# Three orders of work per engine (fill, loop, drain), other stages for the MLP, and gamma taken into the values, in a two-layer attention, MoE and MLP kernel

## The diff under test

Each engine gets three lists: `fill` for iterations 0 to 7, `body` for 8 to 15 (14 and 15 in the loop, before 12 to 15), and `drain` for 16 to 45, in which the MLP's calls stand among the attention's. Its stages are now counted from iteration 0, and several differ by one from the earlier ones plus 16. Which unit is first or last in its group, and hence which one carries a wait, is now worked out for each batch. The product with gamma leaves VectorE (`rzg1_`); GpSimd multiplies the values by it as it places them (`place_v1`). The one-off operations (sums of the weights, statistics of x, loads) get places of their own in the lists. ScalarE's and GpSimd's lists change in the same manner as those shown. In the diff, the calls of `fill` and of `drain` that the diff shows for TensorE are complete; before, `scores1(t, odd, 7)` stood ahead of `pv0(t, odd, 1)` and `scores1_t(t, odd, 2)`.

```diff
-LOAD_V1 = 7
+LOAD_V1 = 6
...
+S0_UNITS = S0, ((2, 3, 0, 1), (2, 3, 0, 1), (3, 2, 1, 0))
...
+S1T_UNITS = S1T, ((1, 4, 0, 3, 2, 5, 7, 6), (1, 6, 4, 0, 3, 2, 7, 5), (1, 6, 4, 0, 3, 2, 7, 5))
+PV0_UNITS = PV0, ((1, 3, 2, 0), (1, 2, 3, 0), (1, 2, 0, 3))
+PV1_UNITS = PV1, ((3, 1, 2, 0), (1, 0, 3, 2), (1, 0, 3, 2))
...
-U_BANK = (("pv0_1", PV0[1]), ("pv1_11", PV1[3]))
-
-STATS3 = 0
-MV3 = 1
-RMS = 3
-XN = 2
-AMAX_IN = 2
-KEEP_AMAX_IN = 3
-SCALE_IN = 3
-DEQUANT_IN = 5
-ROUND_IN = 5
-QUANT_IN = 5
...
-ADD_OUTPUT = 12
-GELU = (10, 9)
+U_BANK = (("pv0", 3), ("pv1", 8))
+
+STATS3 = 16
+MV3 = 16
+RMS = 17
+XN = 17
+AMAX_IN = 18
+KEEP_AMAX_IN = 19
+SCALE_IN = 18
+DEQUANT_IN = 20
+ROUND_IN = 20
+QUANT_IN = 20
...
+SCALE_OUTPUT = 30
+ADD_OUTPUT = 29
+GELU = (26, 25)
...
-LOOP = (12, NB)
+LOOP = (14, NB)
+FILL = 8
+END = NB + 30
...
+        def iterations(engine, fill, body, drain):
+            held.clear()
+            for t in range(0, FILL):
+                fill(t, t % 2)
+            for t in range(FILL, LOOP[0]):
                 body(t, t % 2)
             with engine.Fori(0, (LOOP[1] - LOOP[0]) // 2) as turn:
                 body(turn * 2 + LOOP[0], LOOP[0] % 2)
                 body(turn * 2 + (LOOP[0] + 1), (LOOP[0] + 1) % 2)
-            held.clear()
-            u = 0
-            for t in range(LOOP[1], NB + LAST_STAGE):
-                body(t, t % 2)
-                for _ in range(MLP_RATE if t >= MLP_START else 0):
-                    mlp(u)
-                    u = u + 1
-            for u in range(u, NB + MLP_LAST_STAGE):
-                mlp(u)
+            for order, banks in ((S_BANKS, 2), (ST_BANKS, 2), (T_BANK, 1), (U_BANK, 1), (UT_BANK, 1)):
+                for n in range(banks):
+                    user, stage = [u for m, u in enumerate(order) if m % banks == n][-1]
+                    held[(order[0][0], n)] = ((freed[user], NB - stage),)
+            for t in range(LOOP[1], END):
+                drain(t, t % 2)
 
         def claim(engine, bank):
 
...
                     pool.wait_ge(prepared, V1_ONES)
+                    pool.wait_ge(weights_in, 6 * 16)
                 pool.wait_ge(v1_landed, b * 16 + 16)
                 pool.wait_ge(pv1_done, b * 4)
-                cast(v1[:, :, 0:DH], v1_in[:, odd, :].rearrange("p (h d) -> p h d", d=DH)).then_inc(v1_placed, 1)
+                plain(pool)
+                pool.tensor_scalar(v1[:, :, 0:DH], v1_in[:, odd, :].rearrange("p (h d) -> p h d", d=DH), attn_gamma_all[:, 0:1],
+                                   1.0, ALU.mult, ALU.mult).then_inc(v1_placed, 1)
...
-            def rzg1_(t):
-                b = at(t, RZG1)
-                if b is None:
-                    return
-                dve.wait_ge(rz1_done, b + 1)
-                dve.tensor_scalar(rzg1[:, :], rz1[:, :], attn_gamma_all[:, 0:1], None, ALU.mult).then_inc(rzg1_done, 1)
-
...
-            def body(t, odd):
-                pv1(t, 0, 0)
+            def fill(t, odd):
+                pv1(t, 1, 1)
                 pv1(t, 0, 1)
                 scores1(t, odd, 6)
+                turn_u0(t)
+                scores1_t(t, odd, 1)
+                scores1(t, odd, 0)
+                scores1(t, odd, 2)
+                scores1_t(t, odd, 4)
+                turn_gated(t)
+                scores0_t(t, odd, 1)
+                scores1(t, odd, 1)
+                pv1(t, 1, 0)
+                scores1_t(t, odd, 0)
+                scores0_t(t, odd, 2)
+                scores1(t, odd, 3)
+                turn_q0(t)
+                scores1(t, odd, 7)
+                scores1_t(t, odd, 3)
+                turn_back(t)
+                turn_u1(t)
+                pv0(t, odd, 1)
+                scores1(t, odd, 4)
+                lora(t)
+                scores0_t(t, odd, 0)
+                scores0(t, odd, 2)
+                scores0(t, odd, 3)
+                turn_max1(t)
+                scores0_t(t, odd, 3)
+                turn_xh1(t)
+                scores0(t, odd, 0)
+                scores0(t, odd, 1)
+                ff(t)
+                pv0(t, odd, 3)
+                turn_max0(t)
+                pv1(t, 0, 0)
+                scores1_t(t, odd, 2)
+                scores1_t(t, odd, 5)
+                scores1_t(t, odd, 7)
+                pv0(t, odd, 2)
+                pv0(t, odd, 0)
+                scores1(t, odd, 5)
+                scores1_t(t, odd, 6)
+
+            def body(t, odd):
+                scores1(t, odd, 6)
+                pv1(t, 0, 1)
+                pv1(t, 0, 0)
                 scores1_t(t, odd, 1)
                 turn_u0(t)
                 scores1_t(t, odd, 6)
...
                 turn_q0(t)
                 scores1_t(t, odd, 3)
                 scores1(t, odd, 7)
+                scores1_t(t, odd, 2)
                 pv0(t, odd, 1)
-                scores1_t(t, odd, 2)
                 scores1(t, odd, 4)
                 lora(t)
                 scores0_t(t, odd, 0)
                 scores0(t, odd, 2)
+                pv0(t, odd, 2)
                 scores0(t, odd, 3)
                 turn_max1(t)
                 scores0_t(t, odd, 3)
-                pv0(t, odd, 2)
                 scores0(t, odd, 0)
                 turn_xh1(t)
                 scores0(t, odd, 1)
+                pv0(t, odd, 3)
                 pv0(t, odd, 0)
-                pv0(t, odd, 3)
                 ff(t)
+                turn_max0(t)
+                scores1(t, odd, 5)
                 pv1(t, 1, 1)
-                turn_max0(t)
-                pv1(t, 1, 0)
-                scores1(t, odd, 5)
...
+            def drain(t, odd):
+                pv1(t, 0, 1)
+                pv1(t, 0, 0)
+                scores1(t, odd, 6)
+                scores1_t(t, odd, 1)
+                turn_u0(t)
+                scores1_t(t, odd, 6)
+                turn_back(t)
+                scores1(t, odd, 2)
+                scores1_t(t, odd, 4)
+                scores1(t, odd, 0)
+                scores1_t(t, odd, 0)
+                turn_gated(t)
+                scores0_t(t, odd, 1)
+                scores1(t, odd, 1)
+                scores0_t(t, odd, 2)
+                turn_u1(t)
+                scores1(t, odd, 3)
+                scores1_t(t, odd, 3)
+                turn_q0(t)
+                turn_in(t)
+                scores1_t(t, odd, 2)
+                scores1(t, odd, 7)
+                pv0(t, odd, 1)
+                scores1(t, odd, 4)
+                scores0_t(t, odd, 0)
+                pv0(t, odd, 2)
+                down(t)
+                lora(t)
+                scores0(t, odd, 3)
+                scores0(t, odd, 2)
+                turn_max1(t)
+                scores0_t(t, odd, 3)
+                scores0(t, odd, 1)
+                turn_xh1(t)
+                pv0(t, odd, 0)
+                turn_hid(t)
+                scores0(t, odd, 0)
+                pv0(t, odd, 3)
+                ff(t)
+                pv1(t, 1, 1)
+                up(t)
+                pv1(t, 1, 0)
+                turn_max0(t)
+                scores1(t, odd, 5)
+                scores1_t(t, odd, 7)
+                scores1_t(t, odd, 5)
+
+            iterations(pe, fill, body, drain)
...
+            def fill(t, odd):
...
+                maxima1(t, 7)
+                maxima1(t, 4)
+                if t == 6:
+                    weight_sum(0)
+                moe_out(t)
+                split_max1(t)
+                a1_(t)
+                split_max1_low(t)
+                stats2_(t)
+                if t == 4:
+                    stats0_group(4)
+                maxima0(t, 2)
+                maxima0(t, 3)
+                mv2_(t)
+                maxima0(t, 0)
+                rz1_(t)
+                maxima0(t, 1)
+                split_max0(t)
+                split_max0_low(t)
...
+            def drain(t, odd):
+                xn_(t)
+                logits_(t)
+                top_(t)
+                stats3_(t)
...
+                split_max1_low(t)
+                moe_out(t)
+                maxima0(t, 3)
+                amax_in(t)
+                stats2_(t)
+                maxima0(t, 2)
+                rz1_(t)
+                maxima0(t, 1)
+                mv2_(t)
+                mv3_(t)
+                maxima0(t, 0)
+                a1_(t)
+                split_max0(t)
+                amax_hid(t)
+                copy_hid(t)
+                scale_in(t)
+                quant_hid(t)
+                split_max0_low(t)
+                quant_in(t)
...
+            def drain(t, odd):
+                load_kv(t, odd)
+                store_q0(t)
+                rows1(t, odd)
+                load_v1(t, odd)
+                store_k(t)
+                rows0(t, odd)
+                load_q0(t, odd)
+                store_q1(t)
+                load_k0(t, odd)
+                load_q1(t, odd)
+                load_k1(t, odd)
+                store_out(t)
 
```

(123 more changed lines are left out.)

442 lines of the change are left out of this document (248 added, 194 removed).

## The computation

```
x = x + xattn0(layernorm(x), ctx, ctx)             # 16 heads of 16, causal, over the 128 rows of ctx
x = x + ffn0(layernorm(x))                         # x @ base_w.T + base_b, plus the LoRA experts of the 2 top of 8
x = x + gamma * xattn1(layernorm(x), ctx, ctx)     # 8 heads: q, k, v of (128, 256) cut along the 128, keys along the 256
x = x + ffn1(x)                                    # rms_norm, 8 bit activations, ternary w1 (1024x256), exact gelu, then w2

def bit_linear(x, w):
    xq = clip(round(x * 127 / max|x|), -128, 127) / scale   # max over each row
    wq = clip(round(w / mean|w|), -1, 1) * mean|w|
    return einsum('bsi,oi->bso', xq, wq)
```

## Baseline

| | |
|---|---|
| median of 3 runs | 428.55 us (428.48 to 428.59) |
| the profiled execution | 429.06 us, span 427.3 us |
| TensorE (PE) busy | 321.2 us, 75% of the span |
| VectorE (DVE) busy | 318.1 us, 74% |
| ScalarE (ACT) busy | 266.7 us, 62% |
| GpSimd (POOL) busy | 231.5 us, 54% |
| TensorE busy by stretches of 20 us, from 0 to 400 us | 2.05, 6.33, 12.46, 14.49, 12.14, 16.47, 19.56, 17.23, 18.94, 19.63, 19.27, 18.70, 19.49, 20.00, 17.96, 13.62, 13.76, 16.12, 11.94, 12.86 |

### One profiled run, no edit

One profiled execution on the slowest core, in us unless ns is written; L12 is line 12 of the kernel. 1 busy time (PEld: TensorE's weight loads), 2 busy tenths in 40 slices (PEclk: granted clock), 3 DMA queues, 4 the chain that ended last, 5 costly groups with the idle time before them and its releaser, 6 DMA issues.

```text
span 427.3 us, 10040 instructions
## 1 busy us (share of the span) xinstructions
PE 321.2 (75%) x3010; PEld 198.2 (46%) x3010; DVE 318.1 (74%) x854; ACT 266.7 (62%) x501; POOL 231.5 (54%) x449
## 2 busy tenths in 40 slices
PE   0034296596799899999999999998858567756784
PEld 0023164264465565655665666664334334334453
DVE  6142344558989889998978989998676356999993
ACT  2123154263576798877777777686455247988993
POOL 6165266845748647676866765233513102667654
PEclk9999778886979999999999999999687588899999
DMA  3645865965538647667667667622342200001111
GB/s 98 204 112 162 240 172 151 268 189 145 156 84 240 185 113 212 171 192 211 167 194 205 170 196 186 152 79 74 90 97 68 58 13 2 0 28 37 39 37 63
DMA packets 73134, 56.16 MB, mean 131 GB/s; under 512 B 5376, under 2 KB 62592, under 8 KB 73088
## 3 DMA queue, kind: packets, MB, share of 16 engines
q1 hardware_dynamic: 68896, 50.87, 43.9%
q10 hardware_dynamic: 4192, 4.73, 4.1%
HBM read 36.45 MB, written 18.87 MB: 129 GB/s over the span
## 4 chain that ended last, share of the span: by engine, by line
PE 35%; DVE 23%; DMA 15%; issue 11%; SPq 10%; POOL 3%; ACT 2%; ACTq 0%; POOLq 0%; DVEq 0%
DMA q<-max_t 8%; DVE max L1590 6%; PE ps_st L1084 5%; PE ps_s L1069 5%; PE ps_u L1114 5%; DVE amax L1973 3%; PE ps_st L1051 3%; SPq L613 3%; PE ps_ff L1184 3%; DMA q_parts<-q_t 3%; PE ps_st L1055 3%; PE ps_u L1098 2%; SPq L614 2%; DVE hq_t L2010 2%; PE ps_t L1212 2%
## 5 line engine op out<-in xcount | busy, mean ns | idle before, releaser
L1590 DVE TENSOR_REDUCE max<-ps_s 128x2 f32<-128x512 f32 (+1 forms) x192 | 126.3, 681 | 60.5 <-PE ps_s L1037 35.6
L1349 ACT ACTIVATE p<-ps_st 128x512 f32<-128x512 f32 x128 | 72.4, 596 | 23.7 <-PE ps_st L1084 22.2
L1069 PE MATMUL ps_s<-k,q 96*128 96x256 bf16 x256 | 52.7, 291 | 15.3 <-issue 9.4
L1339 ACT ACTIVATE p<-ps_st 128x512 f32<-128x512 f32 x64 | 38.2, 597 | 36.0 <-PE ps_st L1055 35.2
L1084 PE MATMUL ps_st<-q,k 98*128 98x256 bf16 x256 | 50.5, 297 | 6.2 <-ACT p L1349 2.8
L1051 PE MATMUL ps_st<-mask_k,ident_bf 128*128 128x512 bf16 x64 | 27.8, 435 | 19.2 <-DMA q<-max_t 19.2
L895 POOL TENSOR_SCALAR var<-mv 128x1 f32<-128x1 f32 x32 | 7.2, 225 | 62.9 <-DVE mv L1679 43.4
L1114 PE MATMUL ps_u<-p,v 128*32 128x256 f32 x512 | 38.0, 416 | 1.7 <-issue 1.7
L1353 ACT ACTIVATE xh<-xs,shift,rstd 128x256 f32<-128x256 f32 (+1 forms) x32 | 19.1, 596 | 29.1 <-POOL shift L911 22.5
L1069 PEld LDWEIGHTS ps_s<-k,q 96*128 96x128 bf16 x256 | 20.8, 102 | 35.0 <-issue 22.7
L1033 PE MATMUL ps_s<-mask_q,ident_bf 128*128 128x512 bf16 x64 | 25.8, 403 | 9.0 <-DMA k<-k_parts 9.0
(11 more groups left out here) (148 smaller groups left out, 802.9 us busy)
## 6 DMA issues: line engine op xcount, KB each, us to landing
k_parts<-k_split SPq DMA_DIRECT2D x16, 512.0 KB, 3.9
q<-q_parts SPq DMA_DIRECT2D x32, 256.0 KB, 3.9
k<-k_parts SPq DMA_DIRECT2D x32, 256.0 KB, 3.7
kv_in<-in_kv SPq DMA_DIRECT2D x16, 256.0 KB, 3.6
q_parts<-q_t SPq DMA_DIRECT2D x16, 256.0 KB, 3.7
q<-q_parts SPq DMA_DIRECT2D x32, 128.0 KB, 3.9
k<-k_parts SPq DMA_DIRECT2D x32, 128.0 KB, 3.5
q_parts<-q_split SPq DMA_DIRECT2D x16, 256.0 KB, 2.5
```

The costliest lines, as they stand in the source:

```text
L1069: last = pe.matmul(out_[:, f * D:(f + 1) * D], q1[0:STK, odd, h * D + f * P:h * D + (f + 1) * P], k1[0:STK, odd, h * D:(h + 1) * D], start ...
L1339: act.activation(p0[:, g, :], ps_st[bank_of(ST_BANKS, f"s0t{g}")][:, :], ACT.Exp, scale=SCALE).then_inc(exp0_done[g], 1)
L1349: act.activation(p1[:, h, :], ps_st[bank_of(ST_BANKS, f"s1t{h}")][:, :], ACT.Exp, scale=SCALE).then_inc(exp1_done[h], 1)
L1590: dve.tensor_reduce(out_, src, AX.X, ALU.max, negate=True).then_inc(done, 1)
```

## Measured

New time over old: 0.9609, so faster.

| | before | after |
|---|---|---|
| median (lowest to highest), 10 runs each | 428.57 us (425.48 to 431.31) | 413.44 us (408.44 to 415.79) |
| ratio to before, 95% interval | | 0.9609 (0.9560 to 0.9657) |
| the profiled execution | 429.06 us, span 427.3 us | 414.56 us, span 412.3 us |

The change makes the kernel faster by 3.9%, which is 16.8 us by the ratio and 15.0 us between the two profiled spans. The forecast was 8 us.

What follows compares the result with a forecast made beforehand. The prediction took the kernel outside its steady middle to be bound by waits going round once per iteration, and VectorE to be full in the final MLP. Its terms, 3 + 1.5 + 2.5 + 1, gave 8 us: 420.5 us, range 412 to 428 us.

Steps and rivals of the forecast that it cites:

- Two pv0 units leave the round: Fill: two of four pv0 units go behind the turn of the next maxima, about 0.6 us per round, 3 us.
- a ring: Fill: waits going round once per iteration through TensorE's order, from maxima's rows to the next rows' transfer; one round 15.8 us.
- The weight sum leaves the chain: Fill: the 2.20 us weight sum moves to where VectorE waits for scores; credited 1.5 us.
- The steady middle stays: Full iterations between fill and drain: full of TensorE work, so no change in time.
- The transposed unit first frees k's load earlier: Drain: k's load can be issued about 1.1 us earlier, returned in full in two to three iterations, 2.5 us.
- One batch's xn and cast leave the MLP: Final MLP, VectorE full: xn and quant_in come one iteration earlier, so one batch of each leaves, 1 us.
- the change removes no MLP work: Final MLP: its work stays the same with VectorE busy 19.86 of 20 us; only 1 us was credited.
- The rival, stalls by mixing: Drain: engines stall on MLP operations among attention's, about 1 us in each of ten iterations; near 433 us; slower given 0.14.

## Afterwards

### Why the direction was right and the size too small

Forecast were 420.5 us, 8 us less than before; measured were 413.44 us, and 16.8 us less by the ratio of 0.9609. The sum failed in these steps: it had no term for the start of the fill, which brought 4.3 us; it gave the final MLP 1 us, which brought 3.4 us, since it took the duration of an operation as fixed; and it gave a shorter piece of the fill's round 3 us, of which none is seen. That the time lies within the range is in part luck, as the misses go both ways.

The main cause: the orders and stages of the operations bring the whole gain. With only fill and loop lists new the kernel gained 9.5 us (ratio 0.9779), with only the drain's and the MLP's new 6.0 us (0.9861), and with neither, gamma's move alone left, nothing (0.9994). They act in two ways. Engines ran into a wait early in their list while work that was ready stood behind it, and new orders remove such waits; for one, at the start of the fill, a kernel with that order alone shows it. And operations of VectorE took longer while GpSimd worked on SBUF (0.67 us for 0.28 us, 0.98 us for 0.14 us); new orders part them, and for the MLP a kernel with one call moved shows it. The other shares below are read from traces and have no kernel of their own.

- **The start of the fill, missed altogether: 4.3 us.** The prediction had no term for it. ScalarE waited 14.7 us for batch 2's shift, behind GpSimd's split of k, with a finished q of batch 1 behind it. The profile's page of before had a row for it, ScalarE idle for the shifts 22.5 us in all; the prediction had looked only at full rounds. Moving that one group up in the kernel before brought 2.7 us (plus or minus 2.7) and the copy of q for batch 2 from 40.5 to 38.4 us. In the changed kernel it is at 36.2 us, and k's load, which ends the wait there, took 3.52 us against 5.51 us with the group moved.
- **"Two pv0 units leave the round, 3 us in the fill": mis-sized, 3 us forecast and none seen.** From the copy of q for batch 2 to that for batch 5 the traces with earlier fill lists take 45.0 to 49.2 us, those with the new ones 47.0 to 47.6 us. TensorE's part of a round was 9.6 us before, and 9.4 us and 6.3 us in two rounds after, but behind the 6.3 us the turned maxima waited on ScalarE behind two normalisations of 0.51 and 0.81 us, and the transfer of the rows, 6.21 us in the same round, varies more than what was taken away. The step that failed is taking a shorter piece of a ring for a shorter ring.
- **"The weight sum leaves the chain, 1.5 us": it left, but what that brought is not shown, and another cause was missed.** The sum runs at 78.1 us where VectorE waits, not at 93.5 us. The step from batch 5 to 6 took 17.1 to 17.7 us in the five traces with both earlier lists and 14.8 to 15.7 us in the five with either new. But with the fill's earlier lists and the new loop list the sum stood on the chain as before (2.19 us), and the step took 15.7 us all the same. What got shorter there are two short operations of the router on VectorE, a difference of two logits and the gates, 0.47 and 0.21 us; in the five long steps they took 0.97 to 0.98 us and 0.93 to 0.94 us, each begun just after an operation of GpSimd on k and ended with it. That is 1.2 us. In the four traces with the new fill list these two are short as well, but a third, a cast, took 0.36 to 0.97 us and not 0.15 us, so some 0.7 to 1.3 us are left, beside what the sum's move brings. That either new list does it was not foreseen, and explains in part why putting back one list cost under 3 us each (2.7 and 2.9 us) and both together 10.8 us; the rest is open.
- **"The steady middle stays": nearly right.** The eight full iterations took 128.9 to 134.6 us with the earlier list and 127.6 to 132.6 us with the new one; between the traces of before and after the difference was even 1.8 us the wrong way. Only the step from batch 6 to 7 is mostly shorter, 17.0 to 18.7 us against 18.7 to 20.0 us. There ScalarE's earlier list had the exponentials of the scores behind a small one that waited for the router (1.80 us idle, then TensorE 2.66 us idle for that result).
- **"The transposed unit first frees k's load earlier, 2.5 us in the drain": right in size, its cause shown in part.** Three rounds of maxima, batches 12 to 15, took 43.5 to 45.0 us in the five traces with the earlier drain and 41.1 to 42.8 us in the five with the new order: 2.4 us between the means. With the MLP's calls kept apart but this order new, they took 41.1 us, so it comes from the attention's lists; no kernel has the swap alone. In the traces of before and after, from TensorE's turn of the sums to the last transposed matmul it took 2.18 and 1.11 us in one round, the 1.1 us forecast, and in the next, from VectorE's addition on, 2.98 and 2.58 us. So some 1.5 of the 2.4 us lie where forecast. The wait behind it was read wrongly: before, k's load (3.56 us) had landed at 318.31 us and TensorE went on at 320.21 us, 3.4 us after the last of four issues, k's and then q's; after, q's are issued first, and TensorE goes on 3.3 us after the last issue, so in this round their exchange changed nothing. In the next it was 4.4 against 3.3 us, but the other traces overlap (3.8 to 4.4 us with the earlier order, 3.5 to 4.6 us with the new one). The drain as a whole, 5.1 us shorter between the traces of before and after, took 103.6 to 106.6 us in the five traces with the earlier drain and 101.3 to 104.2 us in the four with the whole new one, 2.7 us between the means. A part of that may be TensorE's granted clock: in the third fifth of the drain, in which TensorE, busy until then, began to wait, it was 0.92 of full speed (a mean over the levels 2.4 and 1.2 GHz) in three of those four and 0.84 in the fourth, which took the 104.2 us, and 0.81 to 0.84 with the earlier drain. No run separates the two.
- **"One batch's xn and cast leave the MLP, 1 us": mis-sized, 3.4 us measured.** The step that failed is "the change removes no MLP work", taken as if an operation's duration were fixed. In the four traces with the earlier MLP list seven of 16 casts of the quantised input took 0.67 us, each started while GpSimd's output addition ran, and after the change all 16 take 0.28 to 0.29 us. VectorE is full there, so batches come every 4.0 us and not every 4.4 us, and seven times 0.39 us is 2.7 of the 3.4 us. Two casts of the hidden values, of 1.21 us in place of 0.69 us, met the addition in the same way, later, where VectorE is less full. With the addition moved in the kernel before, nothing else, the same casts took 0.28 us and the full half got 1.9 us shorter (of the 2.5 us that the change brings there); that kernel gave it back in the later half. The other 0.6 us are what the new stages can have brought there, so the 1 us of the forecast was not far off for what it meant.
- **The rival, stalls by mixing: wrong.** With the MLP's calls set apart the kernel was slower, 417.11 us, by the ratio 6.1 us (plus or minus 3.5), not faster.

### What to carry to other kernels

Fill and drain of a software pipeline deserve their own orders: list, for each engine, the longest idle time at the start of the trace, and ask whether the operation behind the waiting one was ready. Before crediting a shorter piece of a round, follow the round to the engine that takes it up. And where an engine is full, compare the duration of one operation across its instances: two values, 0.28 and 0.67 us here, for the same shape can point to a neighbour; look what ran on the other engine, and whether a change of order parts them.

### What the runs showed of the hardware

A cast on VectorE from SBUF to SBUF (128x256, float32 to bfloat16) takes 0.28 us alone and 0.66 to 0.68 us when it starts while GpSimd adds two SBUF tiles. Shorter operations show it more: a difference of two numbers in each row took 0.14 us alone and 0.98 us when it began 0.07 us after a cast of GpSimd of 1.04 us. It goes both ways, and in these cases who started first kept its time. In the kernel before, late in the MLP, window 409.5 to 410.9 us:

```profile
409.61 0.69 DVE L2001 TENSOR_SCALAR hq<-hr 128x1024 bf16<-128x1024 f32 x1
409.71 1.16 POOL L1007 TENSOR_TENSOR xs<-y,xs 128x256 f32<-128x256 f32 x1
```

Here VectorE's cast started 0.10 us ahead and kept its 0.69 us, and the addition took 1.16 us in place of 0.73 us. Two short casts of the quantised input in that trace started 0.09 us ahead of an addition and also stayed at 0.28 us. The Trainium skill, page "SBUF — State Buffer", section "SBUF: two separate sides", says that VectorE and GpSimd share one pair of SBUF ports as an exclusive lock; it concerns those operations of VectorE that run in a two-port mode, or have two inputs in SBUF while GpSimd's operation reads SBUF, and whoever starts first holds the pair for the whole instruction while the other is blocked. The traces agree, with 0.28 against 0.67 us one way and 0.73 against 1.16 us the other.

The transfer of the rows of maxima in the fill took 2.12 to 6.21 us in the chains of the two kernels, for the same bytes, and rounds varied with it. Two kernels with the same fill order reach batch 5 at 85.3 and 89.5 us (only the drain new, and all lists put back); of these 4.2 us, 2.6 are three such transfers on the chain, 13.4 and 16.0 us together.
